# Attention row maxima: the causal mask added by VectorE's add-and-maximum instead of by mask matmuls on TensorE

**Profile.** The page is one execution under the profiler, slowest core; times in us unless marked ns, Lnnn a source line. Parts: engine busy times, 40 slices in busy tenths (PEclk is TensorE's granted clock), DMA queues, the critical chain, the costliest instruction groups (busy, mean ns, idle before and its releaser), DMA issues. The chain is left out here.

```text
span 1219.6 us, 26695 instructions
## 1 busy us (share of the span) xinstructions
PE 1018.6 (84%) x8478; PEld 826.8 (68%) x8479; DVE 677.2 (56%) x1754; ACT 536.0 (44%) x1008; POOL 249.2 (20%) x285
## 2 busy tenths in 40 slices
PE   4975388999999999999998615999999999999991
PEld 3754266766667766666666414888888888888881
DVE  3544356666767767775775332555555554554550
ACT  2443256766666666665665202233232232332330
POOL 0000200022222211112221130233233233233232
PEclk8998579999999999997998656999999999999996
DMA  5764200011111111111111132232232232232225
GB/s 109 242 217 156 64 1 10 27 45 44 43 42 36 43 37 39 40 38 28 43 43 35 36 109 90 37 54 49 39 53 49 40 53 47 42 53 45 44 36 152
DMA packets 77367, 73.47 MB, mean 60 GB/s; under 512 B 24989, under 2 KB 72919, under 8 KB 77143
## 3 DMA queue, kind: packets, MB, share of 16 engines
q1 hardware_dynamic: 48502, 52.90, 15.0%
q0 software_dynamic: 19424, 19.01, 9.2%
q10 hardware_dynamic: 9408, 1.15, 0.7%
HBM read 43.08 MB, written 33.98 MB: 63 GB/s over the span
## 5 line engine op out<-in xcount | busy, mean ns | idle before, releaser
L1412 ACT ACTIVATE hg<-ps,b1s 128x256 f32<-128x256 f32 x312 | 122.4, 475 | 297.3 <-PE ps L1552 297.1
L1552 PE MATMUL ps<-xs,w1s 128*128 128x256 bf16 x1872 | 215.4, 276 | 21.5 <-issue 15.8
L1552 PEld LDWEIGHTS ps<-xs,w1s 128*128 x1872 | 183.6, 99 | 50.3 <-issue 27.3
L1567 PE MATMUL ps<-w2s,hs 128*128 x1872 | 210.6, 273 | 0.0
L1567 PEld LDWEIGHTS ps<-w2s,hs 128*128 128x128 bf16 x1872 | 183.2, 98 | 20.7
L1514 POOL DMA_INDIRECT acc<-yt,target x78 | 126.4, 1620 | 48.6 <-issue 48.6
L775 POOL DMA_INDIRECT rows<-pay,slot x64 | 77.7, 1215 | 249.3 <-DVE slot L935 219.9
L622 ACT ACTIVATE p<-ps 125x752 f32<-125x752 f32 x128 | 101.9, 796 | 58.9 <-PE ps L1097 57.8
L1455 DVE CAST hs<-hg 128x1024 bf16<-128x1024 f32 x78 | 56.3, 722 | 109.1 <-ACT hg L1412 109.1
L638 ACT ACTIVATE qs<-ps 2x500 fp32r<-2x500 f32 x128 | 74.2, 579 | 52.6 <-PE ps L1129 51.3
L1457 DVE TENSOR_TENSOR hs<-hg,hs 128x1024 bf16<-128x1024 f32 x78 | 95.6, 1225 | 2.7
(11 more groups left out here) (203 smaller groups left out, 1589.8 us busy)
## 6 DMA issues: line engine op xcount, KB each, us to landing
wraw<-in_L_ffn_w SPq DMA_DIRECT2D x16, 1024.0 KB, 7.2
tile_in<-rows SPq DMA_DIRECT2D x39, 272.0 KB, 3.1
h_ln<-acc SPq DMA_DIRECT2D x17, 250.0 KB
acc<-hout SPq DMA_DIRECT2D x16, 250.0 KB
h_new<-acc SPq DMA_DIRECT2D x16, 250.0 KB
acc<-h_new SPq DMA_DIRECT2D x16, 250.0 KB
out<-acc SPq DMA_DIRECT2D x1, 4000.0 KB, 14.6
rows<-p SPq DMA_DIRECT2D x5, 272.0 KB, 6.8
```

What stands on the lines that cost most here:

```text
L1412: ins = act.activation(hg[u][:, j, :], hidden(j), ACT.Gelu, bias=b1s[:, bass.ds(e, 1), j])
L1552: mm = pe.matmul(hidden(j), w, xs[u][:, c, xp, :], start=n == 0, stop=n == 3 * DC - 1)
L1567: mm = pe.matmul(ps[:, BY + u, t * D:(t + 1) * D], hs[u][:, j, hp, t * 128:(t + 1) * 128], w, start=j == 0 and hp == 0 and wp == 0, stop=j ...
```

**Starting point.**

- median of 3 runs: 1223.76 us (1214.11 to 1232.41)
- profiled execution, its own time: 1221.37 us
- its span: 1219.6 us
- PE busy: 1018.6 us (84%)
- PEld busy: 826.8 us (68%)
- DVE busy: 677.2 us (56%)
- ACT busy: 536.0 us (44%)

**Task.**

```python
scores = jnp.einsum('bqhd,bkhd->bhqk', Q, K) / math.sqrt(D_K)
causal = jnp.tril(jnp.ones((Sx, Sx), dtype=bool))
scores = jnp.where(causal, scores, -jnp.inf)
attn = jax.nn.softmax(scores, axis=-1)
out = jnp.einsum('bhqk,bkhd->bqhd', attn, V)
```

**Modification.**

`scores` no longer begins with two matmuls of the mask against the identity; its own matmuls start the banks. `maxima` replaces its two reductions by four instructions, one for each head and each block of queries, which add the mask to the scores, write the sum back to PSUM and take the maximum of the sum; a memset of one element stands ahead of them. The mask for them has the layout of the scores, 125 x 376. `scores_t` keeps its mask matmuls. The tile `x2t` becomes another name of `xnt`.

```diff
-        mask_q = sb("mask_q", [TT, 2, HALF], BF16)
+        mask_q = sb("mask_q", [TT, BS], BF16)
+        tick = sb("tick", [1, 2], F32)
...
-        x2t = sb("x2t", [128, DC, S], F32)
+        x2t = xnt
...
-                pool.affine_select(out=mask_q[:, :, :], in_=mask_q[:, :, :], compare_op=ALU.is_ge, fill=NEG, base=0,
-                                   pattern=[[1, 2], [-1, HALF]], channel_multiplier=1)
+                for t, (lo, hi) in enumerate(((0, HALF), (HALF, BS))):
+                    pool.affine_select(out=mask_q[:, lo:hi], in_=mask_q[:, lo:hi], compare_op=ALU.is_ge, fill=NEG,
+                                       base=t * TT, pattern=[[-1, hi - lo]], channel_multiplier=1)
...
                     dve.wait_ge(s_ps, 2 * m + q + 1)
-                    dve.tensor_reduce(mx[:, 0, 2 * q:2 * q + 2], ps[0:TT, BSC:BSC + 2, 0:HALF], AX.X, ALU.max)
-                    dve.tensor_reduce(mx[:, 1, 2 * q:2 * q + 2], ps[0:TT, BSC:BSC + 2, HALF:BS], AX.X,
-                                      ALU.max).then_inc(max_read, 1)
+                    dve.memset(tick[:, q:q + 1], 0.0)
+                    for a in range(2):
+                        for t, (lo, hi) in enumerate(((0, HALF), (HALF, BS))):
+                            ins = dve.tensor_tensor_reduce(
+                                out=ps[0:TT, BSC + a, lo:hi], in0=ps[0:TT, BSC + a, lo:hi], in1=mask_q[:, lo:hi],
+                                scale=1.0, scalar=NEG, op0=ALU.add, op1=ALU.max,
+                                accum_out=mx[:, t, 2 * q + a:2 * q + a + 1])
+                    ins.then_inc(max_read, 1)
...
-                    for a in range(2):
+                    for a in range(2 if mask is not None else 0):
                         both = ps[0:TT, bank + a, 0:2 * S].rearrange("p (k n) -> p k n", k=2)[:, :, 0:HALF]
                         pe.matmul(both, identb[0:TT, 0:TT], mask[:, :, :], start=True, stop=False,
                                   skip_group_check=True)
...
-                            mm = pe.matmul(ps[0:TT, bank + a, cols], lhs, rhs, start=False, stop=True,
+                            mm = pe.matmul(ps[0:TT, bank + a, cols], lhs, rhs, start=mask is None, stop=True,
...
-                    masked(BSC, mask_q,
+                    masked(BSC, None,
```

More of the change, by code:

```diff
@@ L497, in _ @@
                     pool.memset(w[:, :, :, SPAREB, :].bitcast(F32), 0.0)
-                for m in (mask_q, mask_k, ones):
-                    pool.memset(m[:, :] if m is ones else m[:, :, :], 1.0 if m is ones else 0.0)
+                pool.memset(mask_q[:, :], 0.0)
+                pool.memset(mask_k[:, :, :], 0.0)
+                pool.memset(ones[:, :], 1.0)
                 pool.memset(below[:, :], 1.0)
```

**Predicted.** PE was taken to set the attention stage's pace, busy 29.08 of 31.75 us. A net 1.2 us per sequence, 19 us over 16, less some for clock and noise, gave 1223.8 less 12, 1212 us, range 1188 to 1250.

**Outcome.** The edit cost 1.4% of the run time.

The changed kernel is slower. It took 1241.73 us (median of 4 runs, 1237.71 to 1246.14) against 1224.03 us (4 runs, 1214.11 to 1232.41) before: a ratio of 1.0138, 95% interval 1.0092 to 1.0185. Its profiled span was 1241.4 us. A sequence is counted from one residual add to the next: VectorE's addition `h_new`, one for each sequence. From the first of the attention stage to the last it went from 484.4 to 504.4 us, 20.0 us more; what lies outside changed by 1.8 us.

What follows compares the result with a forecast made beforehand.

Steps and rivals of the forecast that it cites:

- The removed mask matmuls give 2.5 us a sequence: Scores on PE: two mask matmuls fewer in each of eight calls, 2.5 us per sequence, if PE never waits for VectorE.
- The add-and-maximum costs 0.3 to 0.5 us more per call: Maxima on VectorE: four add-and-maximum instructions and a memset for two reductions, 2.4 to 4 us more per sequence, mostly off PE's path.
- 0.8 us are lost at the fourth step: Fourth step: maxima end at 415.92, next scores start at 416.08; no slack, so about 0.8 us is lost there.
- Another 0.5 us for a second tight place and the delayed splits: Attention sequence: a further allowance of 0.5 us for one more tight place and later splits, leaving net 1.2 us per sequence.
- Less some for clock and noise: Whole kernel: the 19 us gain over 16 sequences is cut to 12 us for clock and noise.
- The way to the other side: VectorE's add-and-maximum: further fixed cost of 0.2 us or more, VectorE at 31 us becomes the pace; about 1250 us.

Runs made afterwards that it cites:

- the control: The changed kernel with 16 idle matmuls right behind PE's wait for the normalised rows instead of ahead of it: 1250.41 us, ratio 1.0183.

**Why the prediction was wrong.**

The forecast was 1212 us, a gain of 12; the kernel lost 18 us, so the sign was wrong. The range, up to 1250 us, holds the measured 1241.73 us by luck: its upper end was worked out for another mechanism, the last of the terms below. The measured ratio is 1.0138 (1.0092 to 1.0185).

**The main cause** is that VectorE's longer maxima delay what TensorE waits for, so that taking matmuls from TensorE only made it stand longer, and that its granted clock falls at one of these stands. Times here are counted from VectorE's residual add, one for each sequence. Once in each sequence TensorE waits for normalised rows. GpSimd and ScalarE make them, but they start 11.2 to 11.3 us behind slot numbers that VectorE computes behind a call of maxima. With the mask matmuls alone removed, the slot numbers were done at 4.53 us instead of 4.99 and the wait hardly grew (mean 1.57 us instead of 1.51). With the longer maxima too they were done at 4.95 us; TensorE came to the wait 0.92 us earlier than before, the rows did not (16.1 to 16.5 us before, 16.0 to 16.4 after), and it stood 2.37 us.

At this stand the clock fell from 2.4 to 1.2 GHz in 12 of 12 full sequences, against 6 of 12 before. With 16 idle matmuls, whose result nothing reads, put into this wait the changed kernel took 1211.65 us; the same 16 behind the wait gave 1250.41 us. The kernel before, filled with 10, took 1204.12 us beside 1234.23 us without them. So the clock is the larger part of the loss and not all of it: with the waits filled the changed kernel is still 7.5 us slower.

The split of the 20.0 us by which twelve sequences grew (396.8 to 416.8 us): at full clock a sequence costs 31.88 us before and 32.43 us after, both measured with the wait filled, which makes 12 x 0.55 = 6.6 us; the rest, 13.4 us, is the clock. That the full-clock lengths hold without the filling is supported before (31.8 to 32.1 us in six undisturbed sequences) and assumed after, where none was undisturbed.

**The terms, one by one.**

- *The removed mask matmuls give 2.5 us a sequence.* A little high as work: with them alone removed, TensorE was busy 26.91 instead of 29.08 us, 2.2 us less. But the sequence became only 0.9 us shorter, the more so as TensorE then waited longer for ScalarE's exponentials (16.9 instead of 7.0 us in twelve sequences).
- *The add-and-maximum costs 0.3 to 0.5 us more per call.* Right: 1.40 against 1.01 us from start to end. (The row of 256 columns that the estimate calls an add is a multiplication; the price was borne out all the same.)
- *0.8 us are lost at the fourth step, where the maxima end just before the next scores start.* The place was right; TensorE now waits 0.5 us for the maxima there, once a sequence.
- *Another 0.5 us for a second tight place and the delayed splits.* This step failed, and it decided the sign. I looked for tight places only where TensorE waits for the maxima. Not looked at were 0.9 us at the wait for the normalised rows, which was the longest wait of TensorE before (18.1 us in twelve sequences) and hangs on VectorE's slot numbers; 0.6 us for the attention output, which VectorE normalises behind a call of maxima; 0.4 us for a copy of ScalarE; and 0.3 us for the exponentials. Together with the 0.5 us for the maxima that is 2.7 us of added waits at full clock where the sum allowed 1.3, against 2.2 us less work: a loss of 0.55 us a sequence and not a gain of 1.2.
- *Less some for clock and noise.* This term took 7 us off the gain and was not worked out from a row. It was too small: the clock was the larger part of the loss, 13.4 of 20.0 us. The row of one sequence that the sum was built on had a granted clock of 1.00; other sequences of the same trace took 33.0 to 37.7 us at 0.95 to 0.82, which was there to be seen.
- *The way to the other side: a fixed cost per instruction makes VectorE the pace, 1250 us.* The sign was that of the result, the mechanism was not. There is a fixed read of 142 ns per instruction, hidden behind the next one; VectorE was busy 25.2 of 32.4 us.

With VectorE's half of the change alone (its longer maxima, and the mask matmuls as before) the kernel took 1250.68 us, with TensorE's half alone 1216.01 us, against 1234.23 us before on that chip: 16 us more and 18 us less. Taken singly the removed matmuls give as much as the longer maxima take, yet both together made the kernel slower. The halves don't add up: with the longer maxima in place TensorE waits out most of what it saves. At full clock the removed matmuls shorten a sequence by 0.9 us with the old maxima and by about 0.1 us with the new ones (32.55 to 32.43 us; the first is one sequence).

On another chip the change itself measured 1.0086 (1.0048 to 1.0124), 1239.64 us against 1236.70 us by the medians, less than in the first comparison. The changed kernel took nearly the same time in both comparisons; the kernel before was slower and unsteady in the second, 1220 to 1244 us, its slower runs at lower mean granted clocks (0.919 down to 0.897). So what the change costs depends on how much clock the kernel before loses in a run.

What stays open: why with TensorE's half alone, at a mean wait of 1.57 us where it was 1.51, the clock still fell in eight sequences instead of six (with two such numbers it may be chance), and what decides it in a single sequence. The length of the stand alone does not: in the kernel before the clock fell in a sequence with a stand of 1.30 us and held in one with 1.73 us. That the normalised rows hang on the slot numbers is read from the traces (a distance of 11.2 to 11.3 us in the means of the kernel before, the changed one and each half alone); no run moved the slot numbers by themselves.

The Trainium skill, TensorE: Matmul & The Clock Gate, section "HAM oscillation — how this bites in real kernels", describes a kernel whose waits in every tile throw the clock back, so that each tile starts at half rate. The traces agree in kind: the clock falls at a wait in 12 of 12 sequences of the changed kernel. They differ in size: the waits there are about 3 to 5 us long, and here the clock fell at waits of 1.3 to 2.9 us.

**What to carry to other kernels.**

Taking work off the busiest engine pays only up to its next wait for someone else; list its waits with their releasers first, and follow each back, past the engine that it names, to see whether it hangs on the engine that is to get the work. Here the longest wait named ScalarE and hung on VectorE. An engine that is busy 92% of a stretch with 2.7 us of waits in it is not free of others, and work moved to the engine that it waits for comes back as new waits. Where TensorE's granted clock isn't 1.00 throughout, find where it falls: a few idle matmuls in the wait ahead are a cheap test, and here they were worth about 30 us on both kernels, more than the 12 us that the change was to gain.

**What the runs showed of the hardware.**

- Stands of TensorE of only 1.3 to 2.9 us, in work that was otherwise 90% busy, went with a fall to the half clock. All first falls in a sequence, in all six traces without a filled wait, began 14.9 to 18.1 us after the residual add, within the same wait or up to 2.3 us behind it (but for one sequence of the control, whose only fall came at 24.4 us). The longer the mean stand, the more sequences of twelve had one: 1.51 us, 6; 1.57 us, 8; 1.97 us, 11; 2.37 us, 12. With the wait filled, so that 0.2 to 1.2 us were left of it, one sequence of 24 had a fall, and in another place. Inside one trace the length did not sort the sequences.
- A microsecond at the half clock cost the kernel less than the half microsecond of TensorE's work that it takes away. In the changed kernel 102 us at half clock in twelve sequences cost 27.6 us (416.8 - 12 x 32.43), 0.27 us each; before, 34 us cost 14.2 us, 0.42 each. Where TensorE is slow it waits less for the others: TensorE's waits for the attention output that VectorE normalises were 6.5 us in eleven sequences of the changed kernel at full clock, with the wait filled, and 0.2 us in twelve without the filling. So the new waits and the low clock don't add up in full.
- VectorE's add-and-maximum from PSUM in place runs at nearly the pace of the plain reduction: 250 columns in 458 ns, 126 in 312 ns, against 252 in 420 ns. Its read of the maximum takes 142 ns and overlaps the next instruction.
- Behind its four indirect DMAs GpSimd was late with small work: the second of its two small instructions for the normalised rows started 2.9 to 3.3 us after the last of these DMAs had ended on GpSimd, in all 48 sequences of four traces (the kernel before, the changed one, each half alone), though the first of the two started at different times. So the time of this chain is set by the DMAs, and these wait for VectorE's slot numbers.
